# A transformer block on eight cores: two row normalisations from VectorE to ScalarE, with a shift made by GpSimd

## What was changed

The n1 rows of tiles 8 to 15 and all n2 rows are made by ScalarE as x * rstd + shift, no longer by VectorE as (x - mean) * rstd. GpSimd makes shift = -mean * rstd for them, right after rstd. On ScalarE both stand at the head of a step, ahead of the copy of pT; on VectorE n2 had stood behind the softmax row of the step before, and n1 behind the low part of pT.

```diff
+        shift1, shift2 = sb("shift1", [P, N]), sb("shift2", [P, 1])
...
@@ scalar
+                def normalise1(t):
+                    act.wait_ge(rstd1_made, t - GROUP + 1)
+                    act.wait_ge(shift1_made, t - RING + 1)
+                    act.wait_ge(t1_made, t)
+                    act.activation(n1[:], x_sb[:, t, :], ACT.Identity, bias=shift1[:, t:t + 1],
+                                   scale=rstd1[:, t:t + 1]).then_inc(n1_made, 1)
+
+                def normalise2(t):
+                    act.wait_ge(rstd2_made, t + 1)
+                    act.wait_ge(shift2_made, t + 1)
+                    if t > 0:
+                        act.wait_ge(t2_made, t)
+                    act.activation(n2[:], x_sb[:, t, :], ACT.Identity, bias=shift2[:],
+                                   scale=rstd2[:]).then_inc(n2_made, 1)
...
                 for s in steps:
+                    t = s - 2
+                    if has(t):
+                        normalise2(t)
+                    t = s + T1
+                    if has(t) and s > 0:
+                        normalise1(t)
                     t = s - 1
                     if has(t):
                         act.wait_ge(pt_made, t + 1)
...
@@ vector
                     t = s + T1
-                    if has(t) and (s == -3 or s > 0):
+                    if has(t) and s == -3:
                         normalise1(t)
...
-                    t = s - 1
-                    if has(t):
-                        dve.wait_ge(rstd2_made, t + 1)
-                        if t > 0:
-                            dve.wait_ge(t2_made, t)
-                        dve.tensor_scalar(n2[:], x_sb[:, t, :], mv2[:, 0:1], rstd2[:], ALU.subtract,
-                                          ALU.mult).then_inc(n2_made, 1)
...
@@ gpsimd
                     pool.tensor_tensor(rstd1[:, t:t + 1], ve1[:, t:t + 1], minus_half[:, 0:1],
                                        ALU.pow).then_inc(rstd1_made, 1)
+                    if t >= RING:
+                        pool.wait_ge(rstd1_made, t - GROUP + 1)
+                        pool.tensor_scalar(shift1[:, t:t + 1], mv1[:, t, 0:1], rstd1[:, t:t + 1], -1.0, ALU.mult,
+                                           ALU.mult).then_inc(shift1_made, 1)
...
                         pool.tensor_tensor(rstd2[:], ve2[:], minus_half[:, 0:1], ALU.pow).then_inc(rstd2_made, 1)
+                        pool.wait_ge(rstd2_made, t + 1)
+                        pool.tensor_scalar(shift2[:], mv2[:, 0:1], rstd2[:], -1.0, ALU.mult,
+                                           ALU.mult).then_inc(shift2_made, 1)
```

More of the change, by code:

```diff
@@ L188, in adaln_block_program @@
                              "proba_made", "prob_made")]
-        pool_init, h1_lo, copy_lo, h2_lo, rstd1_made, rstd2_made, r1_added, r2_added = [
-            sem(n) for n in ("pool_init", "h1_lo", "copy_lo", "h2_lo", "rstd1_made", "rstd2_made", "r1_added",
-                             "r2_added")]
+        pool_init, h1_lo, copy_lo, h2_lo, rstd1_made, rstd2_made, shift1_made, shift2_made, r1_added, r2_added = [
+            sem(n) for n in ("pool_init", "h1_lo", "copy_lo", "h2_lo", "rstd1_made", "rstd2_made", "shift1_made",
+                             "shift2_made", "r1_added", "r2_added")]
         MOD_ORDER = (CA, SA, GA, GB, CB, SB)
```

## What the kernel has to compute

```python
mod = (_silu(L0_c) @ L0_wmod).reshape(L0_c.shape[0], 6, 1, -1)
sa, ca, ga, sb, cb, gb = (mod[:, 0], mod[:, 1], mod[:, 2], mod[:, 3], mod[:, 4], mod[:, 5])
ga = (2 * (ga >= 0) - 1) * jnp.maximum(jnp.abs(ga), 0.25)   # gb likewise
h = _layernorm(x) * (1 + ca) + sa
x = x + ga * attention(h)      # 16 heads' width 512, windows of 128 rows every 64 rows, averaged where they overlap
h = _layernorm(x) * (1 + cb) + sb
x = x + gb * (h @ (W + up_aux @ (lora_up @ (lora_down @ down_aux))).T + b)
# _layernorm: (x - mean) / sqrt(var + 1e-5) over the 512 columns
```

## Baseline

| | before |
|---|---|
| time, median of 3 | 294.24 us (292.89 to 295.08) |
| profiled execution | 293.61 us, span of its slowest core 291.8 us |
| spans of the cores | 289.6 to 291.8 us |
| busy: TensorE, VectorE | 249.3 us (85%), 242.7 us (83%) |
| busy: ScalarE, GpSimd | 144.4 us (49%), 126.2 us (43%) |
| chain that ended last, by engine | DVE 42%, PE 35%, ACT 9%, DMA 5% |
| n on VectorE, second norm (L1049), from 120 to 270 us | 12 rows, mean 541 ns |
| n on VectorE, first norm (L803), same stretch | 6 rows, mean 536 ns |
| uT on ScalarE (L684), 128x512 | mean 689 ns |

### Its profile

The page is one execution under the profiler, slowest core; times in us unless marked ns, Lnnn a source line. Parts: engine busy times, 40 slices in busy tenths (PEclk is TensorE's granted clock), DMA queues, the critical chain, the costliest instruction groups (busy, mean ns, idle before and its releaser), DMA issues.

```text
span 291.8 us, 3915 instructions; the slowest of 8 cores (289.6 to 291.8 us)
## 1 busy us (share of the span) xinstructions
PE 249.3 (85%) x1244; PEld 203.0 (70%) x1244; DVE 242.7 (83%) x544; ACT 144.4 (49%) x388; POOL 126.2 (43%) x126
## 2 busy tenths in 40 slices
PE   7992979991898389989797979799999997988885
PEld 6781756670776268868686868688888885776674
DVE  2587799999899878989898989888887887887774
ACT  3642855891345337637373636484345445436332
POOL 1021244696085818271625344363532523632551
PEclk9997799997599969999999999999999999999999
DMA  6999949900610010100010001001001000100012
GB/s 148 265 316 297 288 134 259 274 16 13 202 36 3 1 36 0 38 1 36 0 39 0 36 0 38 10 27 39 0 36 38 0 36 0 38 37 0 36 39 72
DMA packets 10680, 21.07 MB, mean 72 GB/s; under 512 B 1294, under 2 KB 1550, under 8 KB 10660
## 3 DMA queue, kind: packets, MB, share of 16 engines
q1 hardware_dynamic: 10372, 20.82, 23.5%
q10 hardware_dynamic: 288, 0.01, 0.1%
HBM read 16.63 MB, written 4.19 MB: 71 GB/s over the span
## 4 chain that ended last, share of the span: by engine, by line
DVE 42%; PE 35%; ACT 9%; DMA 5%; SPq 4%; issue 4%; POOL 0%; DVEq 0%; ACTq 0%
DVE stage L810 7%; ACT soft L746 5%; DMA x_sb<-wv_wo 5%; DVE weights L1036 4%; DVE max_k L1018 3%; DVE win_max L1016 3%; DVE neg_max L1022 3%; DVE uT L925 2%; DVE junk L985 2%; PE bank_t L516 2%; PE bank_o L308 2%; DVE soft L1040 2%; DVE soft L1042 2%; PE bank_s L308 2%; PE bank_s L493 2%
## 5 line engine op out<-in xcount | busy, mean ns | idle before, releaser
L575 ACT ACTIVATE h<-bank_t,modc 128x128 f32<-128x128 f32 x116 | 43.5, 457 | 14.4 <-PE bank_t L320 11.7
L746 ACT ACTIVATE soft<-bank_s,neg_max 64x128 f32<-64x128 f32 x64 | 22.6, 356 | 42.3 <-DVE neg_max L1022 42.1
L1076 POOL TENSOR_TENSOR h2T<-h,h2T 128x512 fp32r<-128x512 f32 (+1 forms) x16 | 19.6, 1228 | 45.7 <-ACT h2T L567 45.7
L1076 POOL TENSOR_TENSOR hT<-h,hT 128x512 fp32r<-128x512 f32 (+1 forms) x20 | 25.3, 1273 | 24.8 <-ACT hT L567 24.8
L810 DVE CUSTOM_DVE_ANT_0 stage<-stage,r_row 128x512 f32<-128x512 f32 x24 | 27.0, 1178 | 0.9 <-DMA stage<-wmodT 0.9
L308 PE MATMUL bank_v<-vo_w,hT 128*128 128x512 f32 x68 | 26.7, 392 | 0.0
L309 PE MATMUL bank_v<-vo_w,hT 128*128 128x512 f32 x68 | 26.7, 392 | 0.0
L310 PE MATMUL bank_v<-vo_w,hT 128*128 128x512 f32 x68 | 26.5, 389 | 0.0
L308 PE MATMUL bank_s<-hT,uT 128*128 128x256 f32 x64 | 19.4, 303 | 7.1 <-DVE uT L925 7.1
L1080 POOL TENSOR_TENSOR rstd<-ve,minus_half 128x1 f32<-128x1 f32 x12 | 7.7, 646 | 40.0 <-DVE ve L771 40.0
L567 ACT ACTIVATE pT<-bank_s 128x256 fp32r<-128x256 f32 x16 | 6.1, 384 | 38.0 <-PE bank_s L493 38.0
(11 more groups left out here) (262 smaller groups left out, 763.9 us busy)
## 6 DMA issues: line engine op xcount, KB each, us to landing
stage<-wmodT SPq DMA_DIRECT2D x6, 1024.0 KB, 9.4
x_sb<-x SPq DMA_DIRECT2D x16, 256.0 KB, 6.2
out<-x_sb SPq DMA_DIRECT2D x15, 256.0 KB, 2.0
x_sb<-wv_wo SPq DMA_DIRECT2D x4, 512.0 KB, 13.9
x_sb<-wq_wk SPq DMA_DIRECT2D x3, 512.0 KB, 8.4
stage<-wT SPq DMA_DIRECT2D x1, 1024.0 KB, 10.2
x_sb<-wq_wk SPq DMA_DIRECT2D x2, 256.0 KB, 3.5
r_row<-bo SPq DMA_DIRECT2D x1, 256.0 KB, 8.1
```

Of the source, the lines that this page charges most:

```text
L575: last = act.activation(dst[:, k, :], src[:, chunk(k)], ACT.Identity, bias=modc[:, bias, k:k + 1], scale=modc[:, scale, k:k + 1])
L746: last = act.activation(dst[rows, keys], scores[rows, keys], ACT.Exp, bias=neg_max[rows, half + w:half + w + 1], scale=SCALE, accum_out=su ...
L1076: return pool.tensor_tensor(dst, src, high.bitcast(F32), ALU.subtract)
```

## Measured

The edit cost 0.54% of the run time.

| | before | changed |
|---|---|---|
| time, median | 294.24 us (292.61 to 295.41, 15 runs) | 296.21 us (293.72 to 297.20, 15 runs) |
| ratio | | 1.0054, 95% interval 1.0029 to 1.0080 |
| profiled execution | 293.61 us, span 291.8 us | 296.33 us, span 294.5 us |
| busy: TensorE, VectorE | 249.3, 242.7 us | 252.6, 231.8 us |
| busy: ScalarE, GpSimd | 144.4, 126.2 us | 163.1, 132.6 us |

VectorE lost 10.9 us of work and ScalarE gained 18.7 us, and the kernel became 0.5% slower. (On the reference shown above: the scores are products over all 512 columns; the head size enters only by the scale.)

The account below looks back on a forecast made before the run. VectorE was taken as the pace from 110 to 190 us, TensorE as back to back from 190 to about 230 us. Sum: 294.2 - 2.1 (seven tiles) + 0.6 (tail) = 292.7 us, range 288.8 to 296.0.

Parts of the forecast that it names:

- VectorE's two rows are worth almost nothing in the regular steps: Steady part, 110 to 190 us: of some 1.08 us taken off VectorE per tile almost nothing lies on the path.
- From step 8 to 12 TensorE is back to back: From 190 to about 230 us: TensorE is back to back, so nothing changes.
- GpSimd's adds pace the tiny operations: Softmax row: win_max lasts 0.92 and neg_max 1.20 us, each ending as a 1.29 us GpSimd add ends.
- `win_max` would slip ahead of the adds: Steady tiles: win_max precedes the put-off first add and neg_max ends about 0.6 us sooner; net 0.3 us in seven tiles.
- the shift for 0.4 to 0.55 us: GpSimd's new first-norm shift: length estimated from the 0.55 us power beside it; it puts off the row of adds.
- the losing branch: win_max misses the gap: 0.55 us lost in seven tiles, 0.4 us in three tail tiles, 299 us; slower by over 1%: 0.12.
- The second norm's shift was to give back 0.3 us per tile: Steady tiles: putting off the add that holds weights and soft gives back part of 0.6 us, leaving net 0.3 us.
- gaps of ScalarE in the steady part: Before pT and before the exponentials: gaps of 2 to 3 us, so ScalarE can absorb two rows per tile.
- the tail: Last three tiles: the put-off add catches soft instead of weights, 0.2 us lost each, 0.6 us in all.
- the estimate from the latter: ScalarE's normalisation row: about 0.69 us, taken from its uT eviction of the same shape.

## Afterwards

### Why the prediction was wrong

The forecast was 292.7 us, a small gain; measured were 296.21 us, 0.54% over the kernel before (interval 0.29% to 0.80%).

**The main cause** is where GpSimd makes the first norm's shift: ahead of its row of three operations of 1.29 us (called its adds here). The shift and its wait put the adds off by 0.34 us, and in a regular step VectorE's softmax chain ends only as the third add ends. With that one operation moved into GpSimd's idle time behind the adds, and nothing else altered, a regular step fell from 14.3 to 13.9 us and steps 3 to 8 from 71.7 to 69.1 us (68.6 before the change). With the same operation added to the kernel before, and nothing moved to ScalarE, the time rose by 2.8 us (ratio 1.0098).

**The second cause** is where ScalarE makes the first norm of tile 8, and in the time it weighs nearly as much (1.8 us of the mean over the cores, against 2.6 us for the shift). Mending either place alone was enough to undo the slowdown: 292.74 us with the shift moved and 292.77 us with tile 8's row moved, against 293.25 us for the kernel before (0.9981 and 0.9991, both intervals reaching over 1).

**Right: that VectorE's two rows are worth almost nothing in the regular steps.** VectorE has 1.1 us less to do per tile, and stands 1.11 us instead of 0.20 us before the low part of uT, waiting for ScalarE's high part. With the shift out of the way a regular step was 13.9 us, no shorter than the 13.8 of before. From step 8 to 12 TensorE is back to back, 46.8 us in all kernels.

**Right in kind, wrong in sign: GpSimd's adds pace the tiny operations.** The prediction named this mechanism (VectorE's tiny operations each end as a GpSimd add ends) and then forecast that `win_max` would slip ahead of the adds and win 0.6 us per tile. This is the step that failed. It took the shift for 0.4 to 0.55 us from the power beside it; the shift takes 0.27 us. The adds began 1.02 us after VectorE's add of the attention output into x, instead of the 1.2 us forecast; `win_max` came at 1.05 us and missed. The gap was there, 0.2 us further on: with one more 0.27 us operation on GpSimd ahead of the adds, its result not used, `win_max` took 0.17 us instead of 1.28, the step 13.4 us, and the kernel 289.13 us against 293.25. The forecast of the losing branch, the whole shift passed on in each of seven tiles, had been kept as the way to slower, at 299 us; with the shift's true size it is 0.34 us a step. The second norm's shift was to give back 0.3 us per tile; it cost about 0.1 us (13.9 us a step for 13.8 when it alone was added). A gain that hangs on a tiny operation coming 0.1 to 0.2 us before another engine's is not a likeliest case with a price; it is two branches, and they should have had chances of their own.

The Trainium skill, page "SBUF — State Buffer", section "SBUF: two separate sides", says that VectorE and GpSimd share one pair of ports by an exclusive lock: whichever starts first holds it for the whole instruction, when the VectorE operation has two SBUF inputs or runs in a 2-port mode. By that rule `win_max` and `weights` (two SBUF inputs) wait and the statistics (one input) do not; the traces agree (1.28 and 1.03 us against 0.16 when no add runs, and 0.68 us beside an add). `max_k` and `neg_max`, with one tensor input each, wait as well (1.21 and 1.22 us against 0.29 and 0.23); that they run in a 2-port mode would explain it, and no run here shows it. At the last tile, beside an add, ScalarE's n2 took 0.81 us where VectorE's had taken 1.50 (0.54 with no add beside it).

**Missing: ScalarE's list is in order.** n1 of tile 8 was put at the head of step 1, but GpSimd makes its rstd and shift late in step 0. ScalarE stood 4.5 us for the shift, with pT and uT behind it, and step 0 to 1 (from one row maximum on VectorE to the next) grew from 17.5 to 19.2 us. With n1 of tile 8 placed behind uT that step took 16.5 us. The prediction looked for gaps of ScalarE in the steady part alone (there they do exist), and not at the first step in which the new work appears.

**Missing: the clock.** Behind TensorE's stall of 1.5 us per step, waiting for the softmax row, the granted clock had stayed up. In the changed kernel the stall is 1.9 us, and 10 of 32 regular steps had TensorE at 1.2 GHz behind it, for 3.4 us in one on core 6 (granted clock 0.56); each lasted 1.0 us longer (15.3 for 14.3). With one operation added to the kernel before, the stall was 1.8 us and 4 of 32 did. In the kernels whose stall was 1.5 to 1.6 us no regular step did. So the 0.45 us by which an undisturbed step grew (0.34 by the adds' delay, about 0.1 with the second shift) became 0.62 us on average (3.1 us over five steps).

**Wrong in sign: the tail.** A loss of 0.6 us was forecast since the put-off add would catch `soft`. It does (1.32 us), but `weights` is free in exchange, and n2, no longer behind the softmax row in VectorE's list, is ready when TensorE wants it: its transposes start 0.28 us after those of prob for 0.46 before. Steps 12 to 15 took 31.5 us for 31.8, and the last stretch 17.4 for 17.9.

The differences of the means over the eight cores, from step 0 to the end, add up: -0.9 (steps 0 to 3), +3.1 (3 to 8), 0.0, -0.3, -0.5 us, in all +1.4, or 0.5%. The -0.9 us is of little use, since three cores did not get it and the slowest core counts. The other five ran step 1 to 2 in 11.8 us by luck of the very kind that was forecast for every tile: GpSimd's row stood 0.69 to 2.03 us for a row of ScalarE, so `win_max` of step 1 came first and took 0.16 us, not 1.28, the softmax row behind it took 0.35 and 0.48 us (1.29 and 1.37 in core 6), and TensorE's stall was 0.9 us instead of 5.2. Why ScalarE and TensorE came later there on these cores is open.

With the shift moved behind the adds and tile 8's row behind uT, the kernel took 288.81 us against 293.31 (ratio 0.9844, 0.9793 to 0.9895): the idea of the change gains 1.6%, and its two placements had cost more than that.

### What to carry to other kernels

When work moves between engines, look first at what is *inserted ahead of* other work in an in-order list, and in which step it first appears: here a 0.27 us operation on an engine that is busy 43% of the span cost more than 10.9 us taken off VectorE gained. Where small VectorE operations end exactly when GpSimd's end, write down who starts first and by how much; a margin under 0.2 us is two branches, and moving a small GpSimd operation to its idle time, or delaying its row of large ones on purpose, is worth trying before any offload. Ask in each step whose placement changes, since five cores and three parted here at a single 0.16 us operation. Read a stall of TensorE twice: for its length, and for the granted clock behind it.

### What the runs showed of the hardware that was not expected

- More work made it faster: a useless 0.27 us operation on GpSimd ahead of its adds took the step from 14.3 to 13.4 us.
- ScalarE's 128x512 row from SBUF with a bias and a scale per row took 0.81 us, its row of the same shape from PSUM with a bias 0.69 us; the estimate from the latter was 0.12 us short.
- A 128x1 operation of GpSimd is 0.27 us for a multiply by two factors and 0.55 us for a power.
- Stalls of 1.9 us were followed by the lower clock in some steps and not in others: in the changed kernel's core 6 one at 131.7 us was, one at 161.3 us was not (granted clock 1.00 from 161.3 to 164.0 us).
